# A graph network on one core: register loads merged, and layer 3's sums moved a group later in rings of 32 steps

## The chip, the core and the metric

The kernel runs on one core of a Trainium2 chip. The metric is device time in microseconds (us) of one execution of the whole program. Three runs of the kernel before gave 5544.95, 5547.19 and 5550.36 us; the median, 5547.19 us, is the time before.

## The reference

N = 6250 nodes with rows of D = 256, E = 100000 edges sorted by destination, H = 8 heads of C = 32 columns. Four layers follow each other, each adding to the rows x:

```
layer 0: small attention over the first 6250 edges
layer 1: out[dst] += dis[src] * dis[dst] * (x W1)[src]
layer 2: scores = q[dst] . (k[src] + edge part) * scale * edge weight, per head
         out[dst] = sum of softmax over the edges of dst (scores) * v[src];  then a feed forward
layer 3: alpha = leaky_relu(a_src[src] + a_dst[dst] + a_edge)
         out[dst] = sum of softmax over the edges of dst (alpha) * xp[src];  then bias, row norm, gamma, beta
```

The softmax and the sums go over all edges with the same destination. What the change touches is how the kernel walks over the edges in layers 1, 2 and 3.

## The kernel before, in words

**Steps, quads, groups.** A step is up to 128 edges (one per partition) against one tile of 128 destination nodes. There are NS = 832 steps, in groups of G = 16 (NG = 52 groups), and quads of 4. The engines' loops are unrolled over U = 32 steps, two groups, so that each engine jumps back 24 or 25 times in a stage. `ticks` (line 62) writes each engine's loop: at tick u of iteration `it` an engine does what its `body` holds for that tick, with fixed lags. Each engine works strictly in the order of its ticks.

**Layer 1** (`layer1_edges`). GpSimd (POOL) gathers the source rows of each step with an indirect DMA (line 669), TensorE multiplies them with a one-hot matrix (line 750) into one of BANKS = 4 PSUM banks, ScalarE (ACT) evicts the bank of the step before to `k.acc` (line 799) and clears one (line 784). TensorE also turns the edge features and the one-hot matrices, which layers 2 and 3 read back.

**Layers 2 and 3** (`attention_edges`, called with `scored` true and false). POOL gathers rows (line 1068) into a ring `got` of 32 steps; a quad's slots are free again once VectorE (DVE) has made the weighted rows of the quad 32 steps earlier (`s_wgt`). For step t of layer 3:
- at ticks t+5 and t+6 TensorE takes the destination's part of the logits from `a_dst` with the one-hot matrix in bf16: the value is split in three bf16 parts, and each part is a matmul of 8 columns (line 1307), so 12 matmuls in a quad;
- for a group b (steps 16b on) the tick 16b+22 adds the logits (`add_src`, line 1101, which waits for all 16 gathers to land), then the segment maxima: a chain of small DVE operations with five TensorE operations between them (lines 1313, 1316, 1320, 1325, 1329) up to tick 16b+33, with ScalarE's `e_drop` (line 1353) and `e_ex` (line 1358) in it. `e_fac` (line 1201) is the factor by which the sum begun in the group before has to be scaled;
- at tick t+34 DVE makes the one-hot `sel` (line 1221) and the weighted rows `wgt` (line 1224) of a quad, in rings of 16 steps;
- at tick t+U+LATE (LATE = 6) TensorE sums the step into its bank (line 1281). Ahead of a group's first sum DVE multiplies the bank by the factor (line 1213, tick 16b+38), for which all earlier sums must be done. In layer 3 each sum has FILL = 2 matmuls of zeros ahead of it, 248 columns of bf16 into the unused part of the bank (line 1279);
- one tick later ScalarE evicts (line 1369) and clears (line 1334).
Layer 2 is the same walk with other logits: DVE adds, multiplies and reduces rows of 256 for them (lines 1237, 1250, 1255), TensorE takes q of the destination (line 1302), and ScalarE turns the one-hot rows to f32 (line 1348). It has no matmuls of zeros.

**Register loads.** A bank's or a tile's place depends on the data. It is read from the table `k.steps` (int32, four rows) into an engine's registers by `offsets` (line 631), four values at a time. ScalarE does three such loads for every four steps (which bank to evict, where to, which to clear), TensorE one for the bank and, in layers 2 and 3, one for the tile, and both repeat one at the top of each loop.

**Room.** In layer 2 the rings live in the place of the rows `xr`: these are stored to `rows_kept` before (line 1881) and loaded back after it by a `load` that does nothing else (line 1401). In layer 3 `xr` stays where it is, and the rings have a buffer of their own (`le_room`). After layer 3 the load `ld5` brings three vectors of 256, spread over the partitions, before `denominators` starts.

Of the kernel before, what the change touches and what calls it, by code (L numbers as in the profile page):

```python
# [19 lines left out]
P = 128  # L20
# [11 lines left out]
C1 = C + 1  # L32
AW = H * C1
BANKS = 4
OWN, CLEAR, LAST, SLOT = 0, 32, 64, 96
# [7 lines left out]
ROOM = 16 * (P + AW)  # L43
FILL = 2
# [10 lines left out]
I32 = mybir.dt.int32  # L55
ALU = mybir.AluOpType
# [52 lines left out]
def walk_tables(nc, k, src, dst, ew, x, xr):  # L109
    with ExitStack() as c:  # L110
# [3 lines left out]
        all_j = sb("all_j", [P, NS], I32)  # L114
        pad_key = sb("pad_key", [1, P])
# [51 lines left out]
        with nc.Block() as block:  # L167
# [146 lines left out]
            def _(dve):  # L314
# [50 lines left out]
                bank = lambda row: nc.vector.tensor_scalar(row, row, BANKS - 1, 9, ALU.bitwise_and, ALU.logical_shift_left)  # L365
                own, clear, last, slot = (k.steps[n:n + 1, :] for n in (OWN, CLEAR, LAST, SLOT))
                v(nc.vector.tensor_scalar(own, all_j[OWN:OWN + 1, :], 0.0, None, ALU.add))
                v(nc.vector.tensor_scalar(clear, all_j[CLEAR:CLEAR + 1, :], 2.0, None, ALU.add))
                v(nc.vector.tensor_scalar(last, all_j[LAST:LAST + 1, :], 3.0, None, ALU.add))
                v(nc.vector.tensor_scalar(slot, all_j[SLOT:SLOT + 1, :], float(AW), None, ALU.mult))  # L370
                for row in (own, clear, last):
                    v(bank(row))
# [50 lines left out]
def globals_of(nc, c):  # L423
# [22 lines left out]
    k.steps = sb("steps", [P, NS], I32)  # L446
# [189 lines left out]

def layer1_edges(nc, k, table, we, be_row, ef):
# [4 lines left out]
    with ExitStack() as c:  # L642
# [19 lines left out]
        with nc.Block() as block:  # L662
# [76 lines left out]
            def _(pe):  # L739
                at = [None]  # L740

                def body(it, u):
                    t = it * U + u
                    if live(it, u, U, NS):
                        if u % 4 == 0:
                            at[0] = offsets(nc, k.steps[OWN:OWN + 1, ds(t, 4)], mybir.EngineType.PE, (BANKS - 1) * 512)
# [3 lines left out]
                        nc.tensor.matmul(banks[:, ds(at[0][u % 4], D)], sel[:, u % 8, :], got[:, u % R, :], start=False,  # L750
                                         stop=True, skip_group_check=True).then_inc(s_mm, 1)
# [31 lines left out]
            def _(act):  # L783
# [5 lines left out]
                at = [None, None, None]  # L789

                def body(it, u):
                    s = it * U + u
                    if u % 4 == 0:
                        for n, row in enumerate((LAST, SLOT, CLEAR)):
                            at[n] = offsets(nc, k.steps[row:row + 1, ds(s, 4)], mybir.EngineType.Activation,
                                            (NT - 1) * AW if row == SLOT else (BANKS - 1) * 512)
                    wait(act, s_mm, s)
                    wait(act, s_acc, s)
                    nc.scalar.activation(k.acc[:, ds(at[1][u % 4], D)], banks[:, ds(at[0][u % 4], D)], ACT.Copy  # L799
                                         ).then_inc(s_acc, 1)  # L800
                    act.wait_ge(s_clear, s + BANKS)
                    clear(ds(at[2][u % 4], D))
# [152 lines left out]
def attention_edges(nc, tag, k, table, first, a_dst, room):  # L955
# [4 lines left out]
    U, LAG, LATE = 2 * G, 40, 6  # L960
    FW = G * H
    scored = a_dst is None
    QB = U // 4
    with ExitStack() as c:
# [11 lines left out]
        sel = part_of_room(16, P)  # L976
        wgt = part_of_room(16, AW)
        if scored:
            prod, ep, tr = part_of_room(8, D), part_of_room(2, G * C), part_of_room(2, 4 * P)
        else:  # L980
            ae = sb("ae", [P, 2, FW])
        selt = sb("selt", [P, 4, 4 * P], BF16)
        idle = sb("idle", [P, 512], BF16)
        flags = sb("flags", [P, 2, RW])
        lg = sb("lg", [P, 2, FW])
        ex = sb("ex", [P, 2, FW])
        part = sb("part", [P, 2 * P])
        run = sb("run", [P, P])
        mx = sb("mx", [P, P])
# [9 lines left out]
        fac = sb("fac", [P, H])  # L999
        zeros = sb("zeros", [P, AW])  # L1000
# [10 lines left out]
        STATS = (["weighted"] if scored else ["add_src", "add_edge", "ones", "leaky"]) + [  # L1011
# [24 lines left out]
        with nc.Block() as block:  # L1036
            @block.sync
            def _(sp):
# [18 lines left out]
                ticks(sp, NS, U, 2, body, 2)  # L1057
# [4 lines left out]
            def _(pool):  # L1062
                nc.gpsimd.memset(idle[:, :], 0.0).then_inc(s_zero, 1)  # L1063
# [9 lines left out]
            def _(dve):  # L1073
# [8 lines left out]
                def maxima(it, u, slot):  # L1082
# [115 lines left out]
                    if g := now(1, 0, 2):  # L1198
                        b, par, pair = g
                        dve.wait_ge(s_pe, move(b, "factor"))  # L1200
                        nc.vector.tensor_scalar(fac[:, :], px[:, 192:192 + H], 1.0, None, ALU.add).then_inc(s_stat, 1)

                def body(it, u):
                    if g := group(it, u, LATE, 2):
# [8 lines left out]
                        nc.vector.tensor_tensor(bank, bank, fac[:, :].unsqueeze(2).to_broadcast([P, H, C1]), ALU.mult  # L1213
                                                ).then_inc(s_scaled, 1)
                    if q := quad(it, u, U + 2):

                        f, slot, t = q
                        if slot % G == 0:
                            dve.wait_ge(s_ex, it * 2 + (u - 2) // G - 1)
                        wait(dve, s_mm, t - 12)  # L1220
                        nc.vector.tensor_tensor(
                            sel[:, slot % 16:slot % 16 + 4, :], k.iota[:, :].unsqueeze(1).to_broadcast([P, 4, P]),
                            k.drel[:, ds(t, 4)].unsqueeze(2).to_broadcast([P, 4, P]), ALU.is_equal)
                        nc.vector.tensor_tensor(  # L1224
                            wgt[:, slot % 16:slot % 16 + 4, :].rearrange("p s (h c) -> p s h c", h=H),
# [37 lines left out]
            def _(pe):  # L1263
                own_bank, own_tile = [None], [None]

                def body(it, u):
                    a = u - U - LATE
                    if live(it, a, U, NS):

                        t = it * U + a  # L1270
                        if a % 4 == 0 or u == 0:
                            own_bank[0] = offsets(nc, k.steps[OWN:OWN + 1, ds(t - a % 4, 4)], mybir.EngineType.PE,
                                                  (BANKS - 1) * 512)
# [7 lines left out]
                        nc.tensor.matmul(banks[:, ds(own_bank[0][a % 4], AW)], sel[:, a % 16, :], wgt[:, a % 16, :],  # L1281
                                         start=False, stop=True, skip_group_check=True).then_inc(s_mm, 1)
                    for m in range(2):
                        if q := quad(it, u, 5 + m):

                            f, slot, t = q
                            if m == 0 or u == 0:
                                own_tile[0] = offsets(nc, k.steps[SLOT:SLOT + 1, ds(t, 4)] if scored else
                                                      k.step_j[:, ds(t, 4)], mybir.EngineType.PE,
                                                      (NT - 1) * AW if scored else NT - 1)  # L1290
# [3 lines left out]
                            else:  # L1294
                                pe.wait_ge(s_selt[slot // 4 % 4], 16 * (it * 2 + (u - 5) // G + 1))
                                if slot % G == 0 and m == 0:
                                    wait(pe, s_stat, stat(it * 2 + (u - 5) // G - 2, "add_src"))
                            for n in (2 * m, 2 * m + 1):
                                one_hot, tile = (tr[:, slot // 4 % 2] if scored else selt[:, slot // 4 % 4])[
                                    :, n * P:(n + 1) * P], own_tile[0][n]  # L1300
# [681 lines left out]
```

## Time and profile before

| | |
|---|---|
| median of 3 runs | 5547.19 us |
| the profiled execution | 5557.91 us |
| its span | 5556.1 us |
| mean granted TensorE clock, as a share of 2.4 GHz | 0.86 |
| busy: PE / DVE / POOL / ACT | 3654.7 / 3300.9 / 2913.2 / 2283.5 us |
| steady part of layer 1 | 600 to 1650 us |
| steady part of layer 2 | 1950 to 3480 us |
| steady part of layer 3 | 4200 to 5380 us |

Start times count from the start of the span. An "L" number is a line of the kernel. PE is TensorE's matmul, PEld its weight load, SP the engine that issues plain DMAs; a name with q (ACTq) is an engine's sequencer, whose register and branch instructions are not counted as busy. "issue" as a releaser is idle time in which the engine waited for nothing that the profile shows.

### The profile page before, as it was taken

How to read it: one execution, taken by the hardware profiler on the slowest of the kernel's cores; microseconds unless marked ns; L12 is line 12 of the kernel's file. 1: busy time of each engine (PE TensorE's matmuls, PEld its weight loads, DVE VectorE, ACT ScalarE, POOL GpSimd, SP SyncE). 2: the span in 40 equal slices, each digit the busy share in tenths (PEclk: the TensorE clock that was granted, in tenths of full speed). 3: DMA queues.
4: the chain of work that ended last, by engine and by line, in shares of the span. 5: the costliest groups of instructions: out<-in, count | busy, mean ns of one | idle time of the engine just before them, and what ended most of it. 6: DMA issues, size and time to landing. Idle time of an engine off the chain costs nothing. (4 is left out here: it accounts for less than half of the span.)

```text
span 5556.1 us, 101114 instructions
## 1 busy us (share of the span) xinstructions
PE 3654.7 (66%) x18328; PEld 2616.0 (47%) x18329; DVE 3300.9 (59%) x7103; ACT 2283.5 (41%) x6607; POOL 2913.2 (52%) x2871
## 2 busy tenths in 40 slices
PE   1033677777773877666666667489977777777770
PEld 0022455554552744444444444279964555555540
DVE  6434455555556588888888788362225555555559
ACT  2123445545542134444444444433334444444443
POOL 2143677777760265555555555140017666666646
PEclk9976899999886878888888898699988988888895
DMA  4321556566552465565555556200024444444431
GB/s 128 86 70 59 146 167 170 166 168 169 166 162 77 128 178 163 171 168 163 169 168 168 160 167 169 84 1 0 0 78 127 119 118 117 117 119 120 118 80 46
DMA packets 488061, 687.82 MB, mean 124 GB/s; under 512 B 196723, under 2 KB 361937, under 8 KB 487597
## 3 DMA queue, kind: packets, MB, share of 16 engines
q0 software_dynamic: 154832, 464.50, 30.5%
q1 hardware_dynamic: 333020, 221.40, 13.4%
q14 instruction: 183, 1.49, 0.1%
q8 instruction: 26, 0.43, 0.0%
HBM read 591.76 MB, written 95.43 MB: 124 GB/s over the span
## 5 line engine op out<-in xcount | busy, mean ns | idle before, releaser
L1068 POOL DMA_INDIRECT e_got<-t_kv,srct x832 | 905.6, 1088 | 674.5 <-DVE xr L1224 480.4
L1068 POOL DMA_INDIRECT e_got<-t_xp,srct x832 | 857.2, 1030 | 368.0 <-issue 239.3
L1369 ACT ACTIVATE acc<-e_sum x1664 | 646.5, 389 | 981.6 <-PE e_sum L1281 681.4
L669 POOL DMA_INDIRECT l_got<-t,srct x832 | 823.7, 990 | 253.6 <-PE l_sum L750 133.8
L750 PE MATMUL l_sum<-l_got,l_sel 128*128 128x256 f32 x1664 | 627.7, 467 | 290.6 <-DMA l_got<-t,srct 258.6
L1281 PE MATMUL e_sum<-xr 128*128 128x264 f32 x1664 | 597.4, 467 | 151.1 <-ACT e_sum L1334 110.6
L1334 ACT ACTIVATE e_sum<-e_zeros 128x264 f32 (+1 forms) x1672 | 653.6, 391 | 24.6 <-POOL e_zeros L1064 21.8
L1281 PE MATMUL e_sum<-le_room 128*128 128x264 f32 x1664 | 589.3, 440 | 0.0
L1302 PE MATMUL e_pq<-acc,xr 128*128 x1664 | 534.7, 453 | 72.9 <-DVE xr L1250 62.4
L799 ACT ACTIVATE acc<-l_sum x832 | 318.1, 382 | 539.1 <-PE l_sum L750 508.7
L1279 PE MATMUL e_sum<-e_idle 128*128 128x248 bf16 x1664 | 353.6, 299 | 244.4 <-ACT e_sum L1334 121.4
L750 PEld LDWEIGHTS l_sum<-l_got,l_sel 128*128 128x128 f32 x1664 | 284.0, 213 | 452.0 <-issue 447.9
L1281 PEld LDWEIGHTS e_sum<-xr 128*128 128x128 f32 x1664 | 319.1, 216 | 297.3 <-issue 255.1
L1302 PEld LDWEIGHTS e_pq<-acc,xr 128*128 128x128 f32 x1664 | 361.8, 229 | 204.5 <-issue 141.9
L719 DVE CAST l_turned<-l_pr 128x512 bf16<-128x512 f32 x208 | 143.8, 691 | 333.3 <-PE l_pr L768 308.5
L1063 POOL MEMSET e_idle<- 128x512 bf16 x2 | 1.0, 524 | 637.3 <-POOLq L1758 430.5
L784 ACT ACTIVATE l_sum<-l_zeros 128x256 f32 (+1 forms) x836 | 320.0, 383 | 11.5 <-POOL l_zeros L665 11.4
L1250 DVE TENSOR_TENSOR xr<-xr,e_pq 128x512 f32<-128x512 f32 x416 | 278.7, 676 | 66.8 <-PE e_pq L1302 56.6
L1237 DVE TENSOR_TENSOR xr<-e_got,xr 128x1024 f32<-128x1024 f32 x208 | 253.5, 1219 | 105.0 <-DMA e_got<-t_kv,srct 104.9
L1281 PEld LDWEIGHTS e_sum<-le_room 128*128 128x128 f32 x1664 | 292.7, 220 | 17.3 <-issue 0.3
L1279 PEld LDWEIGHTS e_sum<-e_idle 128*128 128x128 bf16 x1664 | 120.9, 103 | 365.1 <-issue 314.5
L596 PE MATMUL p_pj_t<-ident,p_pj_z 128*128 128x128 f32 x392 | 82.5, 296 | 305.4 <-ACT p_pj_z L569 303.6
(288 smaller groups left out, 6726.2 us busy)
## 6 DMA issues: line engine op xcount, KB each, us to landing
e_selt<-one_hot_rows SPq DMA_DIRECT2D x416, 128.0 KB, 2.9
l_ef<-in_edge_attr_dram SPq DMA_DIRECT2D x832, 32.0 KB
one_hot_rows<-l_turned SPq DMA_DIRECT2D x208, 128.0 KB
l_got<-t,srct POOLq DMA_INDIRECT x832
layer_edge_part<-l_ep SPq DMA_DIRECT2D x52, 256.0 KB
xr<-layer_edge_part SPq DMA_DIRECT2D x52, 256.0 KB, 3.8
e_got<-t_kv,srct POOLq DMA_INDIRECT x832
e_got<-t_xp,srct POOLq DMA_INDIRECT x832
```

The lines of the kernel that those rows point to most:

```text
L669: pool.indirect_dma_start(got[:, t % R, :], None, table, bass.IndirectOffsetOnAxis(k.src[:, t:t + 1], 0)).then_inc(s_got[t % R], 16)
L750: nc.tensor.matmul(banks[:, ds(at[0][u % 4], D)], sel[:, u % 8, :], got[:, u % R, :], start=False, stop=True, skip_group_check=True).then_ ...
L784: clear = lambda at: nc.scalar.activation(banks[:, at], zeros[:, :], ACT.Copy).then_inc(s_clear, 1)
L799: nc.scalar.activation(k.acc[:, ds(at[1][u % 4], D)], banks[:, ds(at[0][u % 4], D)], ACT.Copy).then_inc(s_acc, 1)
L1068: pool.indirect_dma_start(got[:, t % U, :], None, table, bass.IndirectOffsetOnAxis(k.src[:, t:t + 1], 0)).then_inc(s_got[t % U // 4], 16)
L1237: nc.vector.tensor_tensor(prod[:, slot % 8:slot % 8 + 4, :].rearrange("p s (h c) -> p s h c", h=H), got[:, slot:slot + 4, 0:D].rearrange(" ...
L1250: nc.vector.tensor_tensor(two, two, pq[:, m * 512:m * 512 + 2 * D], ALU.mult).then_inc(s_mul, 1)
L1279: nc.tensor.matmul(banks[:, ds(own_bank[0][a % 4] + AW, 512 - AW)], idle[:, 0:P], idle[:, 0:512 - AW], start=False, stop=True, skip_group_ ...
L1281: nc.tensor.matmul(banks[:, ds(own_bank[0][a % 4], AW)], sel[:, a % 16, :], wgt[:, a % 16, :], start=False, stop=True, skip_group_check=Tr ...
L1302: last = nc.tensor.matmul(pq[:, 2 * n * D // 2:2 * n * D // 2 + D], one_hot, k.acc[:, ds(tile + AW, D)], start=True, stop=True)
L1334: clear = lambda at: nc.scalar.activation(banks[:, at], zeros[:, :], ACT.Copy).then_inc(s_clear, 1)
L1369: nc.scalar.activation(k.acc[:, ds(at[1][r % 4], AW)], banks[:, ds(at[0][r % 4], AW)], ACT.Copy).then_inc(s_acc, 1)
```

## The change

- `k.steps` becomes int16 with 3*NS columns. Its row for ScalarE holds three values for each step side by side, so `evictions` loads 24 values for 8 steps at once in place of six loads of four. TensorE loads 16 values for 16 steps. The tables' own set-up has a few more operations.
- Layer 3: LATE goes from 6 to 24 and the rings `sel` and `wgt` from 16 to 32 steps; the matmuls of zeros go; a_dst's three parts stand side by side, so that a step's destination logits are one matmul of 24 columns, and DVE adds the three parts up (`parts`) before it adds the source's. The rings lie in the place of `xr`, which is stored before and loaded back in `ld5`.
- Layer 2: LATE from 6 to 8.
- `e_fac` has two buffers, so the next factor needn't wait for the scaling.

The core of the diff:

```diff
-OWN, CLEAR, LAST, SLOT = 0, 32, 64, 96
+EVICT, OWN, SLOT, PART = 0, 32, 64, 96
+IN_ACT, IN_PE = 8, 16
-ROOM = 16 * (P + AW)
-FILL = 2
...
-    k.steps = sb("steps", [P, NS], I32)
+    k.steps = sb("steps", [P, 3 * NS], I16)
...
+def evictions(nc, k, s):
+    v = offsets(nc, k.steps[EVICT:EVICT + 1, ds(s * 3, 3 * IN_ACT)], mybir.EngineType.Activation, (NT - 1) * AW)
+    return [a if n % 3 == 1 else nc.s_assert_within(
+        a, 0, (BANKS - 1) * 512, skip_runtime_bounds_check_because="a bank's number, two bits") for n, a in enumerate(v)]
...
-    U, LAG, LATE = 2 * G, 40, 6
+    U = 2 * G
+    LATE, RING = (8, 16) if scored else (24, 32)
+    LAG = -(-(U + LATE + 1) // 4) * 4
...
-        idle = sb("idle", [P, 512], BF16)
-        fac = sb("fac", [P, H])
+        fac = sb("fac", [P, 2, H])
...
                             dve.wait_ge(s_q, b * 8 + 8)
-                            nc.vector.tensor_tensor(per_step(lg[:, par, :]), last_cols(par),
-                                                    per_step(pq[:, par * 512:par * 512 + FW]), ALU.add).then_inc(s_stat, 1)
+                            nc.vector.tensor_reduce(
+                                per_step(lg[:, par, :]),
+                                pq[:, par * 512:par * 512 + 3 * FW].rearrange("p (s m h) -> p s h m", m=3, h=H), AX.X,
+                                ALU.add).then_inc(s_stat, 1)
+                            own(b, "parts")
+                            nc.vector.tensor_tensor(per_step(lg[:, par, :]), per_step(lg[:, par, :]), last_cols(par),
+                                                    ALU.add).then_inc(s_stat, 1)
...
-                    if g := group(it, u, LATE, 2):
+                    if g := group(it, u, LATE % G, 2 + LATE // G):
...
-                        wait(dve, s_mm, t - 12)
+                        wait(dve, s_mm, t + 4 - RING)
...
-                        if a % 4 == 0 or u == 0:
-                            own_bank[0] = offsets(nc, k.steps[OWN:OWN + 1, ds(t - a % 4, 4)], mybir.EngineType.PE,
-                                                  (BANKS - 1) * 512)
+                        if a % IN_PE == 0 or u == 0:
+                            own_bank[0] = offsets(nc, k.steps[OWN:OWN + 1, ds(t - a % IN_PE, IN_PE)],
+                                                  mybir.EngineType.PE, (BANKS - 1) * 512)
...
-                        for n in range(FILL if not scored else 0):
-                            nc.tensor.matmul(banks[:, ds(own_bank[0][a % 4] + AW, 512 - AW)], idle[:, 0:P],
-                                             idle[:, 0:512 - AW], start=False, stop=True, skip_group_check=True)
...
-                                    o = slot // G * 512 + (slot % G + n) * H
-                                    for part_ in range(3):
-                                        last = nc.tensor.matmul(pq[:, o:o + H], one_hot,
-                                                                a_dst[:, ds(tile * H + part_ * (NT * H), H)],
-                                                                start=(part_ == 0), stop=(part_ == 2))
+                                    o = slot // G * 512 + (slot % G + n) * 3 * H
+                                    last = nc.tensor.matmul(pq[:, o:o + 3 * H], one_hot, a_dst[:, ds(tile, 3 * H)],
+                                                            start=True, stop=True)
...
-                        wait(pe, s_scaled, g[0])
+                        wait(pe, s_stat, stat(g[0] - 1, "fac"))
...
-                        if r % 4 == 0 or u == 0:
-                            for n, row in enumerate((LAST, SLOT, CLEAR)):
-                                at[n] = offsets(nc, k.steps[row:row + 1, ds(s - r % 4, 4)], mybir.EngineType.Activation,
-                                                (NT - 1) * AW if row == SLOT else (BANKS - 1) * 512)
+                        if r % IN_ACT == 0 or u == 0:
+                            at[0] = evictions(nc, k, s - r % IN_ACT)
+                        last, slot, clean = at[0][3 * (r % IN_ACT):3 * (r % IN_ACT) + 3]
...
+                with nc.Block() as block:
+                    @block.sync
+                    def _(sp):
+                        sp.dma_start(k.x_dram.ap(), xrv).then_inc(s_keep3, 16)
                 row_stats(nc, "p16", k, None)
...
-            with nc.sbuf_tensor("le_room", [P, ROOM], F32) as room:
-                attention_edges(nc, "e3", k, t_xp, 0, a_parts, room[:, :])
+            attention_edges(nc, "e3", k, t_xp, 0, a_parts, xrv)
...
-            load(nc, "ld5", [(b3[:, :], spread(bias3)), (g3[:, :], spread(gamma3)), (be3[:, :], spread(beta3))])
+            load(nc, "ld5", [(xrv, k.x_dram.ap()), (b3[:, :], spread(bias3)), (g3[:, :], spread(gamma3)), (be3[:, :], spread(beta3))])
```

Layer 1's TensorE and ScalarE get the same merged loads.

## Rows read from the trace of the kernel before

**Rows 1.** Windows, layers 1, 2, 3: span; busy of PE, PEld, DVE, ACT, POOL; clock; DMA.

```profile
600.00:1650.00 1050.00, 780.62 (x3654) 544.14 (x3652) 545.77 (x1220) 527.10 (x1626) 802.78 (x812) 0.91 0.60 168
1950.00:3480.00 1530.00, 1054.81 (x3582) 700.75 (x3582) 1276.29 (x2196) 651.84 (x1881) 867.86 (x799) 0.85 0.59 168
4200.00:5380.00 1180.00, 891.67 (x5935) 605.96 (x5934) 626.58 (x1532) 543.25 (x1689) 815.13 (x790) 0.89 0.44 118
```

**Rows 2.** Waits of GpSimd in layer 3: total us, times, longest.

```profile
POOL e_got L1068 <- issue: 226.6, 744, 0.3
POOL e_got L1068 <- DVE le_room L1224: 128.8, 46, 5.0
```

**Rows 3.** Line 1124, once a group, in layers 2 and 3: ns min/median/max; first, last start.

```profile
L1124 DVE TENSOR_TENSOR e_lg<-e_lg,neg x51: 291/293/352, 1963.9 to 3498.7; 128x128 f32<-128x128 f32 x51
...
L1124 DVE TENSOR_TENSOR e_lg<-e_lg,neg x51: 291/293/362, 4189.6 to 5379.0; 128x128 f32<-128x128 f32 x51
```

**Rows 4.** Windows: two neighbouring groups of layer 2, two of layer 3.

```profile
2711.00:2739.00 28.00, 19.22 (x72) 12.48 (x71) 25.19 (x45) 13.06 (x38) 17.50 (x16) 0.94 0.64 178
2678.00:2711.00 33.00, 20.54 (x71) 13.65 (x72) 25.18 (x44) 13.25 (x38) 17.29 (x17) 0.84 0.54 154
...
4771.00:4793.00 22.00, 16.50 (x122) 11.40 (x121) 12.66 (x31) 10.78 (x34) 16.60 (x16) 1.00 0.48 133
4793.00:4819.00 26.00, 19.56 (x120) 12.92 (x119) 12.68 (x31) 11.14 (x35) 16.43 (x17) 0.78 0.40 108
```

**Rows 5.** Waits in layer 2: VectorE's three longest, and ScalarE's ahead of e_ex.

```profile
DVE xr L1237 <- DMA e_got<-t_kv,srct: 87.1, 75, 2.3
DVE xr L1250 <- PE e_pq L1302: 56.6, 47, 1.9
DVE xr L1221 <- ACT e_ex L1358: 55.6, 23, 3.1
...
ACT e_ex L1358 <- issue: 95.0, 23, 4.9
```

**Rows 6.** ScalarE's sequencer: a round's loads, and branches in layers 2 and 3.

```profile
L631 ACTq TENSOR_LOAD <-steps x27: 309/479/487, 2381.1 to 2436.8; - x27
...
L79 ACTq COMPARE_BRANCH  x2: 45/45/45, 2682.8 to 2744.7; - x2
L79 ACTq FUSED_REGOPS  x1: 68/68/68, 2687.1 to 2687.1; - x1
...
L79 ACTq COMPARE_BRANCH  x1: 45/45/45, 4554.6 to 4554.6; - x1
L79 ACTq FUSED_REGOPS  x1: 68/68/68, 4554.8 to 4554.8; - x1
```

**Rows 7.** VectorE's longest wait in layer 3.

```profile
DVE e_sum L1213 <- PE e_sum L1281: 171.9, 21, 8.3
```

**Rows 8.** Timeline of TensorE in layer 3: two neighbouring sums at each clock.

```profile
4776.33 0.61 PE L1281 MATMUL e_sum<-le_room 128*128 128x264 f32 x2
...
4776.99 0.61 PE L1281 MATMUL e_sum<-le_room 128*128 128x264 f32 x2
...
4801.96 1.09 PE L1281 MATMUL e_sum<-le_room 128*128 128x264 f32 x2
...
4803.26 0.94 PE L1281 MATMUL e_sum<-le_room 128*128 128x264 f32 x2
```

**Rows 9.** Timeline of TensorE in layer 2: three sums in a row.

```profile
2723.08 1.50 PE L1281 MATMUL e_sum<-xr 128*128 128x264 f32 x6
```

**Rows 10.** DMA issues: the load back of the rows after layer 2, us to landing.

```profile
xr<-rows_kept SPq DMA_DIRECT2D x1, 6272.0 KB, 17.8
```

**Rows 11.** Timeline after layer 3: the first load of ld5, and what waits for it.

```profile
5410.34 0.34 SPq L1401 DMA_DIRECT2D bias3t<-in_L_gnn_bias_dram  x1
...
5415.87 0.52 DVE L1775 TENSOR_SCALAR rd<-acc 128x392 f32<-128x392 f32 x1 [14.94 <-PEq L1397]
```

**Rows 12.** Instructions of line 365, in the set-up of the table.

```profile
L365 DVE TENSOR_SCALAR steps<-steps x3: 581/583/584, 70.7 to 71.9; 1x832 int32<-1x832 int32 x3
```

More of the change, by code:

```diff
@@ L55 @@
 I32 = mybir.dt.int32
+I16 = mybir.dt.int16
 ALU = mybir.AluOpType
@@ L364, in _ @@
                 dve.wait_ge(s_ijback, 48)
[L365 to L372, printed above, removed]
+                evict = k.steps[EVICT:EVICT + 1, :].rearrange("p (s r) -> p r s", r=3)
+                own, slot, part = (k.steps[n:n + 1, 0:NS] for n in (OWN, SLOT, PART))
+                j_of = lambda n: all_j[n:n + 1, :]
+                v(nc.vector.tensor_scalar(own_j[:, 0, :], j_of(EVICT), 3.0, None, ALU.add))
+                v(nc.vector.tensor_scalar(own_j[:, 1, :], j_of(EVICT), 2.0, None, ALU.add))
+                v(nc.vector.tensor_scalar(own_j[:, :, :], own_j[:, :, :], BANKS - 1, 9, ALU.bitwise_and,
+                                          ALU.logical_shift_left))
+                v(nc.vector.tensor_copy(evict[:, 0, :], own_j[:, 0, :]))
+                v(nc.vector.tensor_scalar(evict[:, 1, :], j_of(EVICT), float(AW), None, ALU.mult))
+                v(nc.vector.tensor_copy(evict[:, 2, :], own_j[:, 1, :]))
+                v(nc.vector.tensor_scalar(slot, j_of(SLOT), float(AW), None, ALU.mult))
+                v(nc.vector.tensor_scalar(part, j_of(PART), float(3 * H), None, ALU.mult))
+                v(nc.vector.tensor_scalar(j_of(OWN), j_of(OWN), BANKS - 1, 9, ALU.bitwise_and, ALU.logical_shift_left))
+                v(nc.vector.tensor_copy(own, j_of(OWN)))
                 for c0 in range(0, NT + NC, NC):
@@ L975, in attention_edges @@
         got = sb("got", [P, U, first + AW])
-        sel = part_of_room(16, P)
-        wgt = part_of_room(16, AW)
+        sel = part_of_room(RING, P)
+        wgt = part_of_room(RING, AW)
         if scored:
             prod, ep, tr = part_of_room(8, D), part_of_room(2, G * C), part_of_room(2, 4 * P)
+            part, run, mx, zeros = part_of_room(2 * P), part_of_room(P), part_of_room(P), part_of_room(AW)
+            lg, ex = part_of_room(2, FW), part_of_room(2, FW)
         else:
             ae = sb("ae", [P, 2, FW])
+            part, run, mx, zeros = sb("part", [P, 2 * P]), sb("run", [P, P]), sb("mx", [P, P]), sb("zeros", [P, AW])
+            lg, ex = sb("lg", [P, 2, FW]), sb("ex", [P, 2, FW])
         selt = sb("selt", [P, 4, 4 * P], BF16)
-        idle = sb("idle", [P, 512], BF16)
         flags = sb("flags", [P, 2, RW])
[L985 to L989, printed above, removed]
         cols = sb("cols", [P, 4, G])
@@ L1009, in attention_edges @@
         s_init = sem("sinit")
-        STATS = (["weighted"] if scored else ["add_src", "add_edge", "ones", "leaky"]) + [
+        STATS = (["weighted"] if scored else ["parts", "add_src", "add_edge", "ones", "leaky"]) + [
             "cols_f", "mask", "scan", "scan_b", "cols", "heads", "carry", "chain", "chain_b", "sel0", "ini", "init", "run",
@@ L1056, in body @@
                         sp.dma_start(flags[:, par, 0:RW], k.runs.ap()[ds(b * FW, FW), :]).then_inc(s_ld[par], 16)
-                ticks(sp, NS, U, 2, body, 2)
+                ticks(sp, NS, U, U, body, 2)
                 for n in range(2):
@@ L1286, in body @@
                             f, slot, t = q
[L1287 to L1290, printed above, removed]
+                            if m == 0 and (slot % IN_PE == 0 or u < 4):
+                                own_tile[0] = offsets(nc, k.steps[(SLOT if scored else PART):(SLOT if scored else PART) + 1,
+                                                                  ds(t - slot % IN_PE, IN_PE)], mybir.EngineType.PE,
+                                                      (NT - 1) * AW if scored else (NT - 1) * 3 * H)
                             if scored:
@@ L1761, in _ @@
             v = Chain(dve, s_v)
+            a3 = a.rearrange("p (t h) -> p t h", h=H)
             for m in range(3):
-                part = parts[:, m * n:(m + 1) * n]
-                v(nc.vector.tensor_copy(part, a))
-                v(nc.vector.tensor_tensor(a, a, part, ALU.subtract))
+                part = parts.rearrange("p (t m h) -> p t m h", m=3, h=H)[:, :, m, :]
+                v(nc.vector.tensor_copy(part, a3))
+                v(nc.vector.tensor_tensor(a3, a3, part, ALU.subtract))
 def denominators(nc, tag, k, rd):
@@ L1942, in gnn_kernel, with _ @@
                                                (w3d, None, H, None, [], lambda t: a_dst[:, ds(t * H, H)])])
-                split3(nc, a_dst[:, :], a_parts[:, :], NT * H)
-            with nc.sbuf_tensor("le_room", [P, ROOM], F32) as room:
-                attention_edges(nc, "e3", k, t_xp, 0, a_parts, room[:, :])
+                split3(nc, a_dst[:, :], a_parts[:, :])
+            with nc.Block() as block:
+                @block.sync
+                def _(sp):
+                    sp.wait_ge(s_keep3, 16)
+            attention_edges(nc, "e3", k, t_xp, 0, a_parts, xrv)
         with ExitStack() as s:
```

48 lines of the change are left out of this document (23 added, 25 removed).

## The prediction

> **What bounds the kernel now.** I read the windows by stage first, then each stage's waits, then the period of a group, because a mean over 5556 us says nothing about three loops with different limits.
>
> Layer 1 is bound by the gathers. GpSimd is busy 802.8 us for 812 gathers, 0.99 us each, and between two there is a gap of 0.30 us, as in layer 3, where 744 gaps of "issue" sum to 226.6 us [rows 1, 2]: 812 x 1.29 = 1047 of 1050 us. Nothing that TensorE or ScalarE does faster can show there.
>
> Layer 2 is bound by VectorE, busy 1276 of 1530 us [rows 1]. Its groups come in pairs: 51 instructions of line 1124 span 1534.8 us, over 50 intervals 30.7 us a group [rows 3], but neighbours take 28 and 33 us with the same 25.2 us of VectorE work [rows 4]. In the longer one it waits for ScalarE's e_ex, in 23 of the two-group loop rounds, and for TensorE behind it [rows 5]. ScalarE itself waited for nothing that time: 95.0 us of "issue" in those 23 cases, 4.1 us each [rows 5]. The sequencer rows say where: its loop branch is at 2682.8, the next instruction at 2687.1, 4.3 us later; in layer 3 the same pair is 0.2 us apart [rows 6]. The jump back stops ScalarE for 4.1 us once a round in layer 2 and in no other layer. Both loops hold the same 27 register loads (eight quads and the top, three each), and each load has a register operation beside it; layer 2's round also holds the eight conversions of line 1348 with a wait and a register operation or two, some 20 instructions, and is the longest ScalarE loop of the kernel: counted off the code about 280 instructions, layer 3's about 260. I read the stop as code that has to be fetched again.
>
> The Trainium skill, "Runtime: NRT & Kernel Launch", section "Instruction fetch mechanics", says that code comes in blocks of 256 instructions of which an engine but TensorE holds two, and that a taken branch to a block outside them stalls for a fetch. By it, only a body that spans three blocks stalls, and one of at most 257 instructions never does.
>
> Layer 3 is half bound by the gathers. GpSimd works 815.1 us on 790 of them, 1.03 us each [rows 1], so 1.33 us a step or 21.3 us a group; the groups take 1189.4/50 = 23.8 us [rows 3]. The difference is its wait for VectorE's `wgt`, 128.8 us in 46 places, up to 5.0 us [rows 2]. VectorE in turn sits at the scaling (line 1213), up to 8.3 us at a time, until TensorE has done its sums [rows 7]. Neighbouring groups differ here too, 22 us at clock 1.00 and 26 us at 0.78 [rows 4]: at 2.4 GHz two sums are 0.66 us apart, at 1.2 GHz 1.30 us [rows 8], which is what a gather takes, before TensorE has done anything else. The slow half is TensorE's, the fast half nearly GpSimd's.
>
> **The change part by part.** All against the profiled execution, 5557.9 us, of which 5556.1 are span; the median of the runs is 0.2% less, 5547.2.
>
> Register loads on ScalarE. A round loses 27 loads of four values, 0.31 to 0.49 us each [rows 6], and the register operation beside each; it gains 5 of 24 values (four, and one at the top). So it has 44 instructions fewer, twice what sets it apart from layer 3's, which runs without a stop: the 4.1 us go. What is a 24-value load worth? No row has one; four values are at 0.31 to 0.49 us. Below, one access whatever the size, 0.31; above, in proportion, 6 x 0.49 = 2.9 us. I take 0.7, nearer to the low end, as even four values come at 0.31 in some rows. Per eight steps this is 0.7 for 6 x 0.43 = 2.6 us, and at the upper bound no loss worth naming. In layer 2 all groups become like the shorter one, 28.0 us, of which VectorE works 25.2; the rest is mostly its wait for gathered rows (87.1 us over the stage [rows 5]), which GpSimd can't start before `wgt` frees the slots, so that is late next. I take 27.9: 50 x (30.7 - 27.9) = **-140 us**; bounds 29.0 and 26.9, -85 and -190. LATE 8 in place of 6 and two more ticks at the end: 1 us, set to 0.
>
> The same page states some 200 ns for each register of such a load. By that the load of 24 would be 4.8 us, dearer than the six it replaces; the four-value loads of this trace are under its 0.8 us.
>
> Layer 1: loads go from engines that aren't the bound. **0**; the gathers' 1.29 us hide it, and without that cover it would be worth the 0.2 us a step that ScalarE saves.
>
> TensorE in layer 3. It loses two zero matmuls a step. A sum alone takes 1.50/3 = 0.50 us at full clock [rows 9], some 0.45 without the pipeline's end, so the pair is 0.66 - 0.45 = 0.21 us, and 0.42 at half clock. It also loses eight of twelve small matmuls and most of its loads a quad. At half clock a sum is then 0.9 us, a group's 16 are 14.4, and with the logits', the five of the chain and the bubble at the scaling (1.6, 2 and 0.8 us, estimates) some 19 us. That is under 21.3 even if the clock never rises. The lag of 24 puts the scaling at tick 8 of a group, behind the logits, where VectorE and TensorE meet anyway for the transposition, so its wait no longer stands ahead of `wgt`. Layer 3 then goes at GpSimd's pace, and I take 21.4 us a group: 50 x (23.8 - 21.4) = **-120 us**; bounds 21.2 and 23.0, -130 and -40.
>
> VectorE in layer 3 gains `parts`, 384 values in and 128 out: between the 0.29 us of an operation on 128 columns [rows 3] and three times that. Once a group, 0.5 us, on a VectorE busy 12.7 of 22 us [rows 4]: **0**, hidden by the gathers; without them it would be 26 us.
>
> The end of layer 3: sums run 18 ticks later, after the last gather, where nothing covers them. 18 x 0.5 (full clock, [rows 9]) to 18 x 0.9 (half): **+12 us**, 9 to 16.
>
> The rows of x. Loading them back is 17.8 us [rows 10], first in the queue of ld5, whose three vectors now hold VectorE back 5.5 us [rows 11]. Both end together at about 20: **+14 us**, 12 to 19. The store, the same 6272 KB on SP's queue, goes beside the row statistics; the projection's first stores come behind it in the queue and its four buffers fill: **+4 us**, 0 to 10. Two more blocks: +1.
>
> Set-up: ten operations on one partition where there were seven of 0.58 us [rows 12], two of them over both halves: **+2 us**.
>
> Sum: -140 - 120 + 12 + 14 + 4 + 1 + 2 = -227; 5557.9 - 227 = 5331, and at the median's 0.2% less, **5320 us**.
>
> **The rivals.**
> - Layer 2's stop stays (more registers bring more instructions, or the stop hangs on where the code lies and not on its length). For it: one loop of one length is all the evidence; against: two shorter ones run free, wherever they lie. 5547 + 140 = 5460.
> - Layer 3 keeps its 23.8 us, because without the zero matmuls the clock stays low and latencies along the chain take up what the columns gave. For it: the clock in layer 2, without them, is 0.85 against 0.89 [rows 1]. Against: the sum of 19 us above. 5440.
> - Slower: TensorE at half clock throughout layer 3 is the bound, the waits along the chain stretch as much as the sums (my 19 us has none), and its other savings lie off its path. 26 - 22 us for 0.44 x 26 = 11.4 us of half clock [rows 4] is 0.36 us for each slow microsecond, so a wholly slow group would be 22/(1 - 0.36) = 34 us, less 16 x 0.42 of zeros 27.7: 50 x 3.9 + 33 of the other costs = +228, against 140 in layer 2: 5635 us. It turns the sign from 25.9 us a group. The Trainium skill, "TensorE: Matmul & The Clock Gate", Part 1, says that the throttled state is the default and activity lifts it, which speaks for a lower clock here.
> - Slower too: a merged load stops ScalarE as long as the branch does now. One such stop costs 5 us of a pair of groups (33 against 28); four of them in place of one in layer 2: 25 x 15 = +375, less layer 3's gain: 5700. It decides from 1.2 us above the replaced loads.
>
> **How the numbers follow.** Forecast 0.60, from 5265 (both layers at their lower bounds) to 5400; layer 2's stop stays 0.13; layer 3 unmoved 0.14; both unmoved, so no change within the 0.2% that a measurement of this kernel can tell, 0.02; slower 0.07; the rest 0.04 lies below. Faster 0.91, same 0.02, slower 0.07. The range runs from 5265 to 5465, so that it takes in the first two rivals.
>
> **What would show it.** In the profile after: ScalarE's branch in layer 2 followed within 0.3 us, no "issue" ahead of e_ex, groups all near 28 us. GpSimd in layer 3 with no wait for `wgt`, groups at 21.4, whatever the clock, which I expect lower than 0.89. 24-value loads near 0.7 us. Layer 1 unmoved. A load of 18 us after layer 3. The prediction is wrong if layer 2's groups still alternate, or if GpSimd still waits in layer 3.

## The result, and the profile after

The changed kernel takes **6500.34 us** (median of 4 runs, 6493.41 to 6514.38) against 5546.07 for the kernel before on the same chip (5543.57 to 5550.36): ratio 1.1723, 95% interval 1.1702 to 1.1744. Forecast was 5320, with a range of 5265 to 5465. The change is 17% slower, 800 us above the slowest case that I had priced, 5700. One of the four executions of experiment 8 took 7156 us at a granted clock of 0.56 and is left out of its time and ratio below.

The windows of the steady parts of layers 1, 2 and 3, columns as in [rows 1]:

```profile
700.00:1800.00 1100.00, 719.10 (x3115) 565.91 (x3115) 466.50 (x1037) 444.22 (x1388) 667.50 (x692) 0.74 0.50 136
2350.00:3850.00 1500.00, 928.82 (x3006) 638.94 (x3006) 1067.88 (x1840) 528.66 (x1587) 760.00 (x669) 0.81 0.50 143
4850.00:6150.00 1300.00, 779.58 (x2300) 478.20 (x2301) 544.86 (x1314) 442.59 (x1396) 673.51 (x658) 0.57 0.32 89
```

A gather every 1.29 us in layer 1 has become one every 1100/692 = 1.59 us. In layer 2 no engine is busy above 71.2% of the time, where VectorE was at 83% [rows 1]. When every engine's busy share falls at once, look for time in something that counts as busy nowhere. Here that is the sequencers. Line 638 (`offsets`) in the trace after, ns min/median/max:

```profile
L638 PEldq TENSOR_LOAD <-steps x362: 3787/3962/4180, 570.2 to 6314.4; - x181
L638 ACTq TENSOR_LOAD <-steps x362: 5014/5060/6167, 571.8 to 6326.0; - x181
...
L638 SPq TENSOR_LOAD <-walk x208: 294/300/892, 570.1 to 1875.6; - x104
```

A load of 24 values takes ScalarE 5.06 us and one of 16 takes TensorE 3.96 us, where four values took 0.31 to 0.49 us [rows 6]. Per eight steps, 5.06 us stand where 6 x 0.43 = 2.6 us stood, and in one piece. SyncE's loads of four from the unchanged table `walk` are at 0.30 us as ever.

What such a load does, from the timeline of layer 2:

```profile
2611.05 1.24 PE L1294 MATMUL e_sum<-xr 128*128 128x264 f32 x2 [4.33 <-issue]
2611.95 0.39 ACT L1379 ACTIVATE acc<-e_sum  x1 [5.12 <-issue]
2612.24 0.39 ACT L1345 ACTIVATE e_sum<-xr 128x264 f32 x1
...
2617.45 0.39 ACT L1379 ACTIVATE acc<-e_sum  x1 [4.83 <-issue]
2617.74 0.39 ACT L1345 ACTIVATE e_sum<-xr 128x264 f32 x1
2618.05 0.38 ACT L1379 ACTIVATE acc<-e_sum  x1
2618.33 0.40 ACT L1345 ACTIVATE e_sum<-xr 128x264 f32 x1
```

ScalarE stands for 5 us in "issue" ahead of an eviction and then does the late ones in a row. TensorE, which needs a cleared bank and has a 4 us load of its own, stands too. The waits of layer 2 after (total us, times, longest) show both ends of it:

```profile
POOL e_got L1079 <- DVE xr L1240: 575.2, 128, 9.3
ACT acc L1379 <- issue: 417.9, 85, 5.2
PEld e_sum L1294 <- issue: 395.6, 194, 4.5
...
PEld e_pq L1315 <- issue: 195.9, 63, 3.9
DVE xr L1266 <- PE e_pq L1315: 173.7, 63, 7.5
```

The same waits before, in 1530 us:

```profile
POOL e_got L1068 <- DVE xr L1224: 477.7, 195, 5.8
...
PEld e_sum L1281 <- issue: 235.9, 257, 4.9
...
ACT acc L1369 <- issue: 136.8, 135, 1.6
...
PEld e_pq L1302 <- issue: 116.4, 180, 3.1
```

ScalarE stands in "issue" for 418 us where it was 232 (136.8 and the 95.0 of [rows 5]), TensorE's weight loads for 592 us where it was 352. VectorE waits for TensorE, up to 7.5 us where it was 1.9 [rows 5], and GpSimd for VectorE. In layer 3 it is the same (VectorE's `parts`, line 1112, waits 226.0 us for the logits' matmuls), and in layer 1 GpSimd waits longer for TensorE's sums, before and after:

```profile
POOL l_got L669 <- PE l_sum L750: 132.5, 435, 0.3
...
POOL l_got L683 <- PE l_sum L765: 315.4, 307, 3.8
```

ScalarE's branch in layer 2 no longer stops; after it the next instruction comes at once:

```profile
L79 ACTq COMPARE_BRANCH  x1: 45/45/45, 2389.3 to 2389.3; - x1
L79 ACTq FUSED_REGOPS  x1: 68/68/68, 2389.5 to 2389.5; - x1
```

To see where the time lies in each kernel I take GpSimd's 832 gathers of a layer, from the start of the first to that of the last. Before against after: layer 1 1076.0 and 1308.7 us, layer 2 1578.1 and 1829.5, layer 3 1224.2 and 1600.1; all else 1677.8 and 1759.7. So +233, +251, +376 and +82 us.

### The profile page after: what moved, and what is told of

Its sections match the earlier page's. It is cut to its first block and busy times, and to the rows that moved or that the text cites. A ratio compares the mean times of both kernels' runs of the same rounds, so it can differ in the third digit from the quotient of the medians.

```text
span 6498.0 us, 87465 instructions
## 1 busy us (share of the span) xinstructions
PE 3803.2 (59%) x15000; PEld 2759.4 (42%) x15001; DVE 3334.2 (51%) x7158; ACT 2245.4 (35%) x6607; POOL 2925.4 (45%) x2869
## 5 line engine op out<-in xcount | busy, mean ns | idle before, releaser
L1294 PE MATMUL e_sum<-xr 128*128 128x264 f32 x3328 | 1495.2, 575 | 851.6 <-ACT e_sum L1345 414.5
L1294 PEld LDWEIGHTS e_sum<-xr 128*128 128x128 f32 x3328 | 787.5, 268 | 1145.3 <-issue 1027.7
L765 PE MATMUL l_sum<-l_got,l_sel 128*128 128x256 f32 x1664 | 690.7, 530 | 469.6 <-ACT l_sum L799 290.8
L765 PEld LDWEIGHTS l_sum<-l_got,l_sel 128*128 128x128 f32 x1664 | 373.9, 263 | 544.2 <-issue 521.1
L1345 ACT ACTIVATE e_sum<-xr 128x264 f32 (+1 forms) x836 | 328.8, 394 | 14.9 <-POOL xr L1075 14.8
L1345 ACT ACTIVATE e_sum<-e_zeros 128x264 f32 (+1 forms) x836 | 327.5, 392 | 7.0 <-POOL e_zeros L1075 7.0
L1237 DVE TENSOR_TENSOR xr<-iota,drel 128x512 f32<-128x512 f32 x416 | 283.2, 681 | 8.4 <-issue 0.5
L1319 PEld LDWEIGHTS e_pq<-a_parts,e_selt 128*128 128x128 bf16 x832 | 111.4, 135 | 394.3 <-issue 357.9
L1240 DVE TENSOR_TENSOR xr<-e_got,e_ex 128x1056 f32<-128x1056 f32 x208 | 260.4, 1252 | 0.0
L1240 DVE TENSOR_TENSOR xr<-e_got,xr 128x1056 f32<-128x1056 f32 x208 | 259.8, 1249 | 0.0
```

Of the source, the lines that this page charges most:

```text
L765: nc.tensor.matmul(banks[:, ds(at[0][u % IN_PE], D)], sel[:, u % 8, :], got[:, u % R, :], start=False, stop=True, skip_group_check=True).t ...
L1237: nc.vector.tensor_tensor(sel[:, slot % RING:slot % RING + 4, :], k.iota[:, :].unsqueeze(1).to_broadcast([P, 4, P]), k.drel[:, ds(t, 4)].u ...
L1240: nc.vector.tensor_tensor(wgt[:, slot % RING:slot % RING + 4, :].rearrange("p s (h c) -> p s h c", h=H), got[:, slot:slot + 4, first:].rea ...
L1294: nc.tensor.matmul(banks[:, ds(own_bank[0][a % IN_PE], AW)], sel[:, a % RING, :], wgt[:, a % RING, :], start=False, stop=True, skip_group_ ...
L1345: clear = lambda at: nc.scalar.activation(banks[:, at], zeros[:, :], ACT.Copy).then_inc(s_clear, 1)
```

## The experiments

Three suspects were open: the number of values in a load; its type, since the table also went from int32 to int16; and the rest of the change. Each ratio is against the kernel before as it ran beside that experiment: 5563.75 us for experiments 2, 3 and 7, 5553.44 for 4, 5, 8 and 9, 5544.10 for 6 and 10.

**1. Loads alone.** A small program loads registers from a table of zeros and uses one of them, in one execution: `wide[0:1, 0:n]` (int32) or `narrow[0:1, 0:n]` (int16), n from 1 to 24.

> Leaves out everything of the reference; it only loads registers from tables of zeros, each load four times, with one small operation behind each. ScalarE takes 1, 2, 3, 4, 5, 6, 8, 12, 16 and 24 int32 values, then 1, 2, 4, 6, 8, 12, 16 and 24 int16 values, then loads of 4 or 8 at other offsets, then loads of 4 int32 values on partitions 32, 64 and 96 and of 24 int16 values on partition 96; VectorE takes 1, 4, 5, 8, 16 int32 and 4, 8 int16 values. Theory (the number of values sets the time, 0.21 us for each, beyond the first four, which come for 0.3 us): int32 and int16 alike give 0.3 us up to 4 values, then about 0.21 us a value: 8 in 1.7, 16 in 3.4, 24 in 5.0 us, on VectorE too. Rival A (int16 is the slow part): int32 stays near 0.3 to 0.5 us up to 24 values, and int16 is slow from few values on. Rival B (a straight line from the first value): 1 value 0.2, 4 values 0.8 us, and the four-value loads of the kernel before were faster for another reason.

Line 64 in ScalarE's sequencer, four single loads: 4 and 24 int32 values, 4 and 24 int16 values:

```profile
L64 ACTq TENSOR_LOAD <-wide x1: 321/321/321, 5.7 to 5.7; - x1
...
L64 ACTq TENSOR_LOAD <-wide x1: 1475/1475/1475, 12.1 to 12.1; - x1
...
L64 ACTq TENSOR_LOAD <-narrow x1: 881/881/881, 15.5 to 15.5; - x1
...
L64 ACTq TENSOR_LOAD <-narrow x1: 5022/5022/5022, 27.3 to 27.3; - x1
```

All of them, medians of four, in us:

```
values           1     2     3     4     5     6     8     12    16    24
int32, ScalarE  0.47  0.49  0.69  0.31  0.56  0.77  0.55  0.78  1.00  1.48
int16, ScalarE  0.27  0.48   -    0.88   -    1.29  1.71  2.53  3.36  5.02
int32, VectorE  0.33   -     -    0.35  0.59   -    0.59   -    1.10   -
4 int32 values from offset 1 or 2: 0.91, 0.92; on partition 64: 0.50, on 32 and 96: 0.32, 0.31
```

My theory fell: 24 int32 values take 1.48 us, not 5. **The type is the slow part.** An int16 value costs 0.207 us, each by itself ((5.02 - 0.27)/23); in int32, four values from an offset that is a multiple of four cost 0.23 us together, and what is left over or off that grid costs some 0.2 us each (a first value alone 0.47). Rival A was right, except that int32 grows a little too.

**2. Everything but the merge.** The kernel after with the loads of before:

```diff
-    k.steps = sb("steps", [P, 3 * NS], I16)
+    k.steps = sb("steps", [P, NS], I32)
...
-                        if r % IN_ACT == 0 or u == 0:
-                            at[0] = evictions(nc, k, s - r % IN_ACT)
+                        if r % 4 == 0 or u == 0:
+                            for n, row in enumerate((LAST, SLOT, CLEAR)):
+                                at[n] = offsets(nc, k.steps[row:row + 1, ds(s - r % 4, 4)], mybir.EngineType.Activation,
+                                                (NT - 1) * AW if row == SLOT else (BANKS - 1) * 512)
```

> The kernel after with the register loads of the kernel before (four int32 values each, one table per row): everything of the change but the merge. Theory (the loads alone lost the time): ScalarE's stop at the branch of layer 2 stays, layer 1 and 2 are as before, layer 3 shows what the deeper lag and the missing zero matmuls are worth: 21.4 to 23 us a group, and with the 33 us of added costs 5450 to 5540 us. Rival (TensorE at half clock without its zero matmuls is the bound of layer 3): groups of 27 us or more, 5700 us and above.

5442.59 us, ratio 0.9788 (0.9772 to 0.9804). That is 7 us under the forecast's lower end. Gathers: layer 1 1074.9 us, layer 2 1482.8, layer 3 1172.7. The half clock doesn't bind: layer 3 gains 51 us at a clock of 0.70 (window, columns as in [rows 1]):

```profile
4200.00:5200.00 1000.00, 722.98 (x2470) 453.92 (x2468) 583.13 (x1409) 472.53 (x1499) 784.90 (x707) 0.70 0.46 125
```

GpSimd's waits in that window are one row:

```profile
POOL e_got L1065 <- issue: 215.4, 707, 0.3
```

and the line of its gathers (busy us, mean ns, idle before):

```profile
L1065 POOL DMA_INDIRECT e_got<-t_xp,srct x707 | 785.8, 1111 | 215.4 <-issue 215.4
```

Its wait for VectorE [rows 2] is gone, as forecast, but a gather is 1.11 us where it was 1.03. The timeline shows where that comes from (start, duration):

```profile
4537.17 0.95 POOL L1065 DMA_INDIRECT e_got<-t_xp,srct  x1 [0.30 <-issue]
4538.42 1.23 POOL L1065 DMA_INDIRECT e_got<-t_xp,srct  x1 [0.30 <-issue]
4539.96 1.47 POOL L1065 DMA_INDIRECT e_got<-t_xp,srct  x1 [0.30 <-issue]
4541.73 0.95 POOL L1065 DMA_INDIRECT e_got<-t_xp,srct  x1 [0.30 <-issue]
...
4538.76 1.25 DVE L1226 TENSOR_TENSOR xr<-e_got,e_ex 128x1056 f32<-128x1056 f32 x1
4540.52 1.25 DVE L1226 TENSOR_TENSOR xr<-e_got,e_ex 128x1056 f32<-128x1056 f32 x1
```

Gathers beside VectorE's `wgt` are the long ones, the others take 0.95. Over the whole layer the 297 gathers that overlap a `wgt` take 1.39 us on average (up to 2.04), the 535 others 0.95. Before, 329 overlapped one, at 1.16 us: GpSimd then stood waiting for `wgt` during part of it, which I take for the reason. Layer 2 surprised: the forecast kept its stop at the branch, and it left too, though the loop body still has 282 instructions.

**3. The merge alone**, in int16, in the kernel before (the loads of the diff ahead, lag and rings as they were).

> The kernel before with the merged int16 loads alone (24 values on ScalarE, 16 on TensorE); lag, rings, zero matmuls and the logits' matmuls as before. Theory (the loads alone lost the time): layer 1 at 51 us a round of 32 steps (41 before), layer 2 at 72 (61 before), layer 3 at 30 us or more a group: 6350 to 6500 us. Rival (part of the loss is the clock or the deeper lag of layer 3): layers 1 and 2 the same, layer 3 near its 23.8 us: 6060 us.

6938.28 us, ratio 1.2469 (1.2448 to 1.249): over the forecast of 6350 to 6500, and slower than the whole change with its 1.1723. Gathers 1315.1, 2033.7 and 1851.9 us. So the rest of the change is a gain even here. That with lags of 6 steps a stop of 5 us reaches the others sooner would explain it, and is argued, not shown. Which of its parts absorbs most in layer 2 (a lag of 8, the second buffer of `e_fac`) was not taken apart.

**4. The type alone.** The kernel before, four values at a time as before, the table in int16.

```diff
-    k.steps = sb("steps", [P, NS], I32)
+    k.steps = sb("steps", [P, NS], I16)
```

> The kernel before with its table in int16 in place of int32, and its loads of four values unchanged in place and number. Theory (the type alone loses the time): a load of four values takes 0.88 us in place of 0.3 to 0.5, 24 of them 21 us of ScalarE in a round of 32 steps, as much as four loads of 24 int16 values (20 us); slower than before in all three layers, but less than the merged int16 loads in the kernel before (6938 us), since nothing stops for 5 us at once: 5900 to 6500 us. Rival (int16 costs only where many values are loaded at once): 5560 us.

6113.78 us, ratio 1.1009 (1.0989 to 1.1029). Line 632, all loads from the table on ScalarE and TensorE:

```profile
L632 ACTq TENSOR_LOAD <-steps x2022: 883/1059/2045, 572.4 to 5964.7; - x184
...
L632 PEldq TENSOR_LOAD <-steps x882: 982/995/1182, 570.8 to 5962.3; - x177
```

Gathers 1215.5, 1726.8 and 1461.7 us. Two steps can now be priced: type alone is +10%, and merging the int16 loads takes it to +25% (experiment 3), though it saves a little load time on ScalarE (5.06 us for six of 0.88 to 1.06, 5.3 to 6.4). What it adds is the length of one piece, 4 and 5 us. In layer 3 it also adds something else: there TensorE's tile loads came from the int32 table `walk` until the merge, and are int16 only with it; that part was not taken apart.

**5. The type undone in the change.**

```diff
-    k.steps = sb("steps", [P, 3 * NS], I16)
+    k.steps = sb("steps", [P, 3 * NS], I32)
```

> The kernel after with one letter group changed: the table of merged offsets is int32 in place of int16, so every load has the same 24 and 16 values, aligned to 16 bytes. Theory (the type sets the time of a load: an int16 value 0.21 us, four aligned int32 values 0.23 us together): 24 values in 1.5 us, 16 in 1.0; layer 1 back at 41 us a round of 32 steps, layer 2 at 28.5 to 29 us a group without a stop at the branch, layer 3 at GpSimd's pace, 22.4 to 22.7 us: 5400 to 5450 us, the whole loss gone, and at or a little under the version without the merge (5443). Rival (merging itself costs, whatever the type: one long stop where there were six short ones): layers 2 and 3 stay well above, 5700 us or more.

**5409.15 us**, ratio 0.9741 (0.9727 to 0.9755): one type turns 17% slower into 2.6% faster, the best kernel of this study beside experiment 10, which equals it. Line 638:

```profile
L638 PEldq TENSOR_LOAD <-steps x362: 1102/1277/1302, 573.0 to 5236.9; - x181
L638 ACTq TENSOR_LOAD <-steps x362: 1476/1497/1680, 574.6 to 5243.4; - x181
```

Gathers 1073.5, 1483.9 and 1157.1 us, all else 1696.4. Against before that is -2.5, -94.2, -67.1 and +18.6, together -145. Only the type of the table differs between this kernel and the change, so the loss is the type's.

**6. Merged int32 loads alone**, in the kernel before; the walk's two rows move into free columns of the table, for room.

> The kernel before with the merged loads alone, as in the version at 6938 us, but with the table in int32; the walk's two rows move into free columns of that table, for room. Everything else (lag 6, rings of 16, zero matmuls, twelve small matmuls a quad) as before. Theory (type and not merge was the loss; a body of about 238 instructions never stops at its branch): a load of 24 is 1.5 us, layer 2 without the stop as in the shifted kernel, 5470 to 5490 us. Rival (a load of 1.5 us is a stall of its own that the six short ones were not, and with a lag of only 6 steps nothing absorbs it): layer 2 and 3 no better than before, 5550 us or more.

5490.64 us, ratio 0.991 (0.9896 to 0.9923), just over the forecast's top end of 5490. Layer 2's gathers 1522.6 us: the stop at the branch is gone, but it is 25 us behind experiment 7, which has no stop either; that a load of 1.5 us is still felt at the old lag would explain it, and is argued, not shown. Layer 3 stays at 1228.1.

**7 and 8. The stop at the branch.** Two kernels move the loop of layer 2 on ScalarE by instructions that do nothing else: 64 in the kernel before, and 15 in the version of experiment 2, which puts its body where it lies in the kernel before.

```diff
+                if scored:
+                    for n in range(64):
+                        act.sem_inc(s_nop, 1)
```

> The kernel before with 64 more instructions on ScalarE between the first clears of layer 2 and its loop, so that the same loop body lies 64 instructions further on. Theory (the stop at the branch depends on how many blocks of code the body touches, which hangs on where it starts as well as on its length of 282 instructions): the 4.2 us stop goes, or appears in layer 3 in its place, whose body of 264 is shifted too; without it layer 2 has 28 us groups throughout and the kernel takes 5410 us. Rival (length alone decides): the stop stays in layer 2, none in layer 3, 5547 us plus 4 us for the 64 instructions.

> The version without the merge, with 15 more instructions on ScalarE ahead of layer 2's loop, which puts its 282-instruction body at the very place where it lies in the kernel before (1548 instructions behind the first; the version without the merge has it at 1533, the one with 64 more at 1610, and neither stops). Theory (place and length together decide whether the jump back has to fetch): the 4.2 us stop is back in every round of layer 2, whose long groups go back to 33 us: 5443 + 25 x 3.5 = 5530 us. Rival (the stop left for another reason, such as the other instructions of the round): no stop, 5443 us.

With 64 more: 5484.03 us, ratio 0.9858 (0.9841 to 0.9874), no stop, layer 2's gathers 1497.3 us. With 15 more: 5487.77 us, ratio 0.9882 (0.9862 to 0.9903), gathers 1543.9, 61 us more than in experiment 2, and the stop is back. Line 78 of ScalarE's sequencer, with the 15:

```profile
L78 ACTq COMPARE_BRANCH  x1: 45/45/45, 2302.6 to 2302.6; - x1
L78 ACTq FUSED_REGOPS  x1: 68/68/68, 2307.2 to 2307.2; - x1
```

and in experiment 2, without them:

```profile
L78 ACTq COMPARE_BRANCH  x1: 45/45/45, 2347.4 to 2347.4; - x1
L78 ACTq FUSED_REGOPS  x1: 68/68/68, 2347.6 to 2347.6; - x1
```

By a count of the instructions in ScalarE's traces, the same 282 instructions stop at their place in the kernel before (twice: there and here), and don't 15 instructions earlier (experiment 2) or 62 later (the 64). The absolute numbers in the expectation, 1548, 1533 and 1610, hang on how loops are counted; the argument uses only their differences. **Place and length together decide**, not length alone. The Trainium skill, "Runtime: NRT & Kernel Launch", section "Instruction fetch mechanics", has code held in two blocks of 256 instructions. The runs agree, since a body of 282 lies in two or in three blocks by where it begins, and one of 237 (the change's) in two at most; no trace shows the blocks themselves. The price of the stop was overrated in the prediction and in both expectations here: it is 61 to 81 us for the layer, 2.4 to 3.2 a round.

**9 and 10. The zero matmuls.** Taken out of the kernel before (FILL = 0), and put back into experiment 5.

> The kernel before without its zero matmuls, nothing else changed. Leaves out nothing of the result, the zeros add nothing. Theory (layer 3 sits at the wait for the sums only in part, and a lower clock takes back what the columns give): the granted clock in layer 3 falls from 0.88 to 0.6 or 0.7, groups stay within 1 us of 23.8: 5500 to 5610 us. Rival (half clock binds without the zeros unless the sums are moved later): 26 us a group or more, 5670 us. Rival (the zeros were in the way): 22.5 us a group, 5490 us.

> The int32 version of the kernel after (5409 us) with the two zero matmuls a step of layer 3 put back. They add nothing to the result. Theory (layer 3 goes at GpSimd's pace, so neither TensorE's clock nor its columns matter): clock in layer 3 up from 0.73 to 0.85 or more, groups as before at 22.3 us, 5400 to 5420 us. Rival (the lower clock held layer 3): groups down to 21.8 us and 5380 us. Rival (the zeros bring back TensorE's wait): 23 us, 5450 us.

Without them, before: 5562.02 us, ratio 1.0019 (1.0007 to 1.003); the clock in layer 3 falls to 0.60 and its gathers take 1240.0 us, 16 more. With them, experiment 5: 5407.87 us, ratio 0.9747 (0.9732 to 0.9762), the same as without; clock 0.87, gathers 1150.3 us. Once GpSimd is the bound, the clock is worth nothing that can be told from scatter: layer 3 is 7 us shorter, and layer 2, which this edit doesn't touch, 6 us longer (1490.0 against 1483.9). The windows of layer 3, experiment 9 and experiment 10:

```profile
4200.00:5380.00 1180.00, 944.40 (x4298) 611.88 (x4296) 618.96 (x1515) 534.19 (x1663) 823.96 (x782) 0.60 0.43 116
...
4200.00:5150.00 950.00, 693.24 (x3754) 454.67 (x3753) 568.70 (x1375) 466.65 (x1448) 741.44 (x685) 0.87 0.46 127
```

## Why the prediction was wrong

**The step that failed is "What is a 24-value load worth?"** with 0.7 us and bounds of 0.31 and 2.9. Measured: 5.06. Both bounds went by rows of loads of int32, and the change loads int16; the type stands in the diff and was never priced, so the upper bound "in proportion, 6 x 0.49" was proportion in the wrong unit. Within its own premise the bound holds: in int32 the load is 1.48 us. TensorE's loads of 16, 3.96 us, had no term at all. By the prediction's own reckoning the sign turns 1.2 us above the replaced loads; the load was 2.5 us above them.

The sentence on the 200 ns a register was there, with "the load of 24 would be 4.8 us", and was put aside because four-value loads were under its 0.8 us. They were fast because they held four aligned int32 values, 0.31 us together in experiment 1. The Trainium skill, "Runtime: NRT & Kernel Launch", section "Instruction fetch mechanics", states about 200 ns a register, on a page that speaks of registers loaded from HBM. For loads from this kernel's tables the trace agrees for int16 values (0.207 us each). For aligned int32 ones it doesn't (1.48/24 = 0.06 us), and the measurement decides.

**Layer 1: 0** failed with it: +233 us. "The gathers' 1.29 us hide it" took the load at 0.7 us and looked only at ScalarE's total time. Loads of about 1 us in experiment 4 already cost 140 us there; that the rest is the length of one stop against four banks is argued.

**Layer 2, -140.** The mechanism was right: the stop at the branch is gone in the profile after, and in experiment 5 the groups run at 28.8 us. The size, without the loads' loss (experiment 5), is -94, where I took 27.9 us a group; 61 to 81 of it is the stop (experiments 7 and 8). The reason given, length, was half of it.

**Layer 3, -120.** GpSimd at its own pace was right, at any clock, once the loads are right (experiments 2, 5 and 10). The term was mis-sized by the gather: 1.09 to 1.11 us where I took the 1.03 of a GpSimd that was waiting beside `wgt`; -67.

**The end, +12 and +14**: from the last gather's start to the end, experiment 5 has 209.6 us and the kernel before 186.8, so +23 for the 26. The sum is right; the two terms were not taken apart. All else comes out at -4 where +7 was given.

**The rivals.** "A merged load stops ScalarE as long as the branch does now" was nearest to what happened, with 0.07 shared between two cases and 5700 us. It counted layer 2 alone (+375, measured +251) and gave layer 3 its full gain, where layers 1 and 3 lost 609 us more, with TensorE's own stops in them. The half clock is refuted: the 0.57 of layer 3 after stands beside the stops, and the same layer without them runs at GpSimd's pace at 0.70.

With the int32 table the ratio 0.9741 on 5547 gives 5404 us, inside the range that I gave for the change as I had read it, and 84 us above the forecast. The terms of layers 2 and 3 would then still be 46 and 53 us too large.

## What to carry to other kernels

Price a register load by its type and alignment as well as its count: a smaller type saved room and cost 3.6 us a load. An engine that stands in its sequencer shows in no busy time, so read the sequencer's own rows as soon as all busy shares fall together. And a term without a row, on an engine that others wait for in every step, needs a bound from each thing that the diff changes in it, not only from its size; if one credible source puts it outside the bound, the range has to reach there.

## What the runs showed of the hardware

- A register load costs 0.207 us for each int16 value on ScalarE (0.27 for one, 5.02 for 24), and on VectorE 0.95 for four and 1.83 for eight. Four aligned int32 values cost 0.31 us, less than one (0.47; on VectorE 0.35 and 0.33), and each further four 0.23; off that grid four cost 0.91, and on partition 64 0.50.
- The same loop of 282 instructions on ScalarE costs some 4.1 us a jump or 0.2, by where it starts; 15 instructions ahead of it decide (experiments 2 and 8).
- A gather of GpSimd takes the engine 0.95 us alone and 1.39 on average, up to 2.04, beside VectorE's product of 128x1056 (layer 3, experiment 2).
